# Reordering the expert stage, the second projection and the fold between two attentions

**Profiler page.** How to read it: one execution, slowest core, us unless ns; L and a number is a source line. 1 busy time by engine, 2 the same in 40 slices (tenths; PEclk the granted TensorE clock), 3 DMA queues, 4 the chain that set the end, 5 groups by cost and what they waited for, 6 DMA issues and landing times.

```text
span 464.1 us, 6196 instructions; the slowest of 8 cores (457.6 to 464.1 us)
## 1 busy us (share of the span) xinstructions
PE 418.0 (90%) x2246; PEld 214.6 (46%) x2246; DVE 340.2 (73%) x553; ACT 258.4 (56%) x499; POOL 87.3 (19%) x153
## 2 busy tenths in 40 slices
PE   7799869999999999999999898989999999999992
PEld 3575633333333333334437776765367433333341
DVE  5578657888989898985454876875976898994343
ACT  2634247778787777776762253043211677777850
POOL 6324320000313040400220333122100000101111
PEclk9889879999999999999999998999989999999996
DMA  6105461624140101030002000000000000000000
GB/s 169 40 25 138 102 138 25 114 84 127 29 116 5 48 6 45 12 108 6 0 1 79 1 1 0 1 1 1 3 0 6 0 6 0 6 0 7 11 24 11
DMA packets 16530, 17.36 MB, mean 37 GB/s; under 512 B 5930, under 2 KB 12644, under 8 KB 16500
## 3 DMA queue, kind: packets, MB, share of 16 engines
q1 hardware_dynamic: 16116, 16.84, 13.8%
q10 hardware_dynamic: 224, 0.07, 0.1%
q0 software_dynamic: 160, 0.05, 0.0%
HBM read 12.48 MB, written 4.33 MB: 36 GB/s over the span
## 4 chain that ended last, share of the span: by engine, by line
PE 65%; DVE 14%; ACT 10%; DMA 4%; issue 3%; POOL 2%; SPq 0%; ACTq 0%; POOLq 0%; DVEq 0%
PE psum L938 19%; PE psum L966 17%; ACT scratch L894 9%; DVE minus_max L854 6%; PE psum L916 4%; PE psum L586 3%; PE psum L672 3%; PE psum L1287 3%; PE psum L1683 2%; PE psum L1288 2%; PE psum L1289 2%; PE psum L1243 2%; DMA max_parts<-max_parts 2%; DMA x_res<-in_x 1%; PE psum L929 1%
## 5 line engine op out<-in xcount | busy, mean ns | idle before, releaser
L854 DVE TENSOR_REDUCE minus_max<-psum 128x1 f32<-128x1024 f32 x192 | 225.7, 1218 | 42.3 <-PE psum L916 41.8
L894 ACT ACTIVATE scratch<-psum 128x512 f32<-128x512 f32 x384 | 199.3, 608 | 66.3 <-PE psum L966 66.1
L938 PE MATMUL psum<-scratch,v_blocks 128*32 128x512 f32 x768 | 104.0, 614 | 2.7 <-ACT scratch L904 1.1
L966 PE MATMUL psum<-q_stack,k_stack 50*128 50x512 f32 x256 | 90.6, 457 | 14.9 <-ACT scratch L894 9.9
L916 PE MATMUL psum<-k_stack,q_stack 48*128 48x512 f32 x256 | 92.8, 466 | 4.0 <-DMA q_stack<-q_rows 1.9
L966 PEld LDWEIGHTS psum<-q_stack,k_stack 50*128 50x128 f32 x256 | 40.9, 188 | 83.0 <-ACT scratch L894 63.4
L966 PE MATMUL psum<-k_stack 50*128 50x512 f32 x128 | 42.9, 452 | 4.4 <-ACT scratch L894 3.1
L916 PEld LDWEIGHTS psum<-k_stack,q_stack 48*128 48x128 f32 x256 | 40.0, 188 | 10.1 <-DVE minus_max L854 3.8
L916 PE MATMUL psum<-k_stack 48*128 48x512 f32 x128 | 42.7, 455 | 0.2 <-DVE minus_max L854 0.2
L840 POOL TENSOR_TENSOR max_parts<-turned,zeros 128x32 fp32r<-128x32 f32 x12 | 3.0, 250 | 180.7 <-DVE turned L859 180.7
L966 PEld LDWEIGHTS psum<-k_stack 50*128 50x128 f32 x128 | 19.0, 184 | 35.3 <-ACT scratch L894 28.2
(11 more groups left out here) (190 smaller groups left out, 443.6 us busy)
## 6 DMA issues: line engine op xcount, KB each, us to landing
expert_raw<-in_expert_w SPq DMA_DIRECT2D x8, 256.0 KB, 3.0
q_stack<-q_rows SPq DMA_DIRECT2D x14, 128.0 KB, 3.6
k_stack<-k_rows SPq DMA_DIRECT2D x6, 256.0 KB, 4.5
q_rows<-staging SPq DMA_DIRECT2D x6, 256.0 KB
x_res<-in_x SPq DMA_DIRECT2D x4, 256.0 KB, 4.3
k_rows<-staging SPq DMA_DIRECT2D x4, 256.0 KB
q_stack<-q_rows SPq DMA_DIRECT2D x14, 64.0 KB, 3.2
scratch<-in_wq SPq DMA_DIRECT2D x1, 896.0 KB, 4.6
```

The costliest lines, as they stand in the source:

```text
L854: dve.tensor_reduce(m.minus_max[:, par, unit:unit + 1], m.psum[:, bank:bank + 2, :], AX.XY, ALU.max, negate=True).then_inc(self.item_done, 1)
L894: act.activation(self.probs[s % self.P_SLOTS][:, h, :], m.psum[:, self.st_bank(r, i)[0], :], ACT.Exp, scale=SCALE).then_inc(self.exp_done, 1)
L938: ins = pe.matmul(m.psum[h * VW:(h + 1) * VW, self.PV_BANK, :], self.values(r, s, h), self.probs[s % self.P_SLOTS][:, h, :], start=(s == 0 ...
L966: pe.matmul(m.psum[:, bank, :], self.keys(rows, r, h // 2, slice(s * P, (s + 1) * P)), self.queries(rows, r, h // 2, slice(0, HQ)), start= ...
```

**Starting point.**

| what | value |
|---|---|
| median of 3 runs | 465.89 us (465.37 to 466.41) |
| profiled execution | 466.0 us, span 464.1 us |
| spans of the cores | 457.6 to 464.1 us |
| PE busy | 418.0 us (90%) |
| DVE busy | 340.2 us (73%) |
| ACT busy | 258.4 us (56%) |
| expert sets on PE | 243.6 to 310.1 us |
| second projection up to the first item | 310.2 to 324.9 us |
| maxima of half 0 complete and turned by DVE | at 350.97 us |
| items up to the first score of half 0 | 324.9 to 362.2 us |

**Computes.**

```python
x = L0_attn_x                                             # (4, 1024, 256), 16 heads of 16
x = x + _layernorm(_L0_attn_ref(_layernorm(x), ...))      # softmax attention, Wout, own residual
x = x + _layernorm(_L0_ffn_ref(_layernorm(x), ...))       # gate over 8 experts + 2 nulls, top 2
x = x + _layernorm(_L1_attn_ref(_layernorm(x), ...))      # 16 query heads, one shared key/value head
x = x + _layernorm(_L1_ffn_ref(_layernorm(x), ...))       # real(ifft(fft(x) @ w)) + bias
...
expert_out = einsum('td,edh->teh', x, expert_w) + expert_b
out = einsum('te,teh->th', combine_w, expert_out)         # combine_w: the two normalised gate weights
```

**Change tried.** Expert stage: for pairs 1 to 3 the two tiles of set 0 stand before and behind the turn of the weights, the output product of the pair after next stands ahead of the biases, x is turned behind set 1, and set 2 precedes the gates. ScalarE copies the turned z and the turned weights of the next pair ahead of that pair's period and normalises u ahead of the exponentials; VectorE takes the gate logits behind set 2. GpSimd computes the second projection's reciprocal roots ahead of an addition. The first turn of the second projection stands ahead of the last expert set. Second projection: four query units instead of three stand ahead of the items, VectorE adds the first rows before it centres, ScalarE takes signed rows before it normalises, and a warm-up matmul is gone. Items: the seven warm-up matmuls of places 8 to 10 are gone, the values of chunk 1 move to place 4, and the 24 fold steps run over places 5 to 10, 14 of them behind place 7. All loads of the first maxima are issued by SyncE, and the fold's third copy is waited for at the third score.

```diff
@@ -790,7 +790,7 @@
             if 0 <= r + 1 < self.halves:
                 if not self.by_pool(r):
                     self.store_max(sp, r)
-                    self.load_max(sp, r, (1,) if r == -1 else (1, 0))
+                    self.load_max(sp, r, (1, 0))
                 else:
                     self.hooks.sync_stored(sp, r)
             self.hooks.sync(sp, self, r)
@@ -1215,12 +1215,12 @@
                 take_rstd(1, self.y_stats, self.y_rstd, p, p < self.PAIRS)
             if self.has(p + 2):
                 bring(p + 2)
+            if p == self.PAIRS - 1:
+                follow.take_rstd(pool, 0)
             if self.has(p - 1) and p < self.PAIRS:
                 pool.wait_ge(self.y_normal, p)
                 last = self.x_pair(p - 1)
                 pool.tensor_tensor(last, last, self.yn, ALU.add).then_inc(self.y_added, 1)
-            if p == self.PAIRS - 1:
-                follow.take_rstd(pool, 0)
 
     def turn(self, pe, bank, src):
         for k in range(KC):
@@ -1274,9 +1274,9 @@
                             self.m.expert_b[:, :], start=True, stop=True)
         ins.then_inc(self.bias_full, 1)
 
-    def experts(self, pe, p, s):
+    def experts(self, pe, p, s, tiles=(0, 1)):
         m, par = self.m, p % 2
-        for t in range(2):
+        for t in tiles:
             ge(pe, self.added, 4 * (self.SETS * p + s - 2) + 3 + t if self.SETS * p + s >= 2 else 0)
             if s == 0 and t == 0:
                 pe.wait_ge(self.low_ready, p + 1)
@@ -1315,34 +1315,36 @@
 
     def tensor(self, pe, attention, follow):
 
-        for p in self.periods():
-            now, first = self.has(p), p == 0
+        for p in range(self.PAIRS):
+            first, ahead = p == 0, self.has(p + 2)
             if first:
                 self.biases(pe, p)
                 self.experts(pe, p, 1)
                 pe.wait_ge(attention.out_done, attention.halves)
-            if self.has(p + 2):
+            if ahead:
                 self.turn_z(pe, p + 2)
-            if now and not first:
+            if first:
+                self.turn_x(pe, p + 1)
+                self.product_u(pe, p + 2)
+            else:
+                self.experts(pe, p, 0, (0,))
                 self.turn_weights(pe, p)
-                self.experts(pe, p, 0)
+                self.experts(pe, p, 0, (1,))
+                if ahead:
+                    self.product_u(pe, p + 2)
                 self.biases(pe, p)
-            if self.has(p + 2):
-                self.product_u(pe, p + 2)
-            if self.has(p + 1):
-                self.turn_x(pe, p + 1)
-            if now:
-                self.experts(pe, p, 2 if first else 1)
+                self.experts(pe, p, 1)
+                if self.has(p + 1):
+                    self.turn_x(pe, p + 1)
+            self.experts(pe, p, 2)
             if self.has(p + 1):
                 self.gates(pe, p + 1)
-            if now:
-                for s in range(3 if first else 2, self.SETS):
-                    self.experts(pe, p, s)
-            if p == self.PAIRS - 1:
+            else:
                 pe.wait_ge(self.u_ready, self.PAIRS)
                 follow.turn(pe, 0)
-                pe.wait_ge(self.wt_ready, self.PAIRS)
-                follow.keys(pe, 0)
+            self.experts(pe, p, 3)
+        pe.wait_ge(self.wt_ready, self.PAIRS)
+        follow.keys(pe, 0)
         pe.wait_ge(self.bias_ready, self.PAIRS)
         pe.wait_ge(self.added, 4 * self.SETS * self.PAIRS - 4)
 
@@ -1423,18 +1425,21 @@
         ge(act, self.added, 4 * self.SETS * (p - 1))
         act.copy(self.flat(self.y_bias[p % 2]), self.m.psum[:, self.XT_BANK, :]).then_inc(self.bias_ready, 1)
 
+    def copy_weights(self, act, p):
+        act.wait_ge(self.wt_full, p + 1)
+        ge(act, self.bias_full, p - 1)
+        act.copy(self.wt[:, p % 2, :, :].rearrange("e t q -> e (t q)"),
+                 self.m.psum[0:EXPERTS, self.GATE_BANK, P:3 * P]).then_inc(self.wt_ready, 1)
+
     def scalar(self, act, follow):
         m = self.m
         for p in self.periods():
-            par, nxt = p % 2, (p + 1) % 2
-            if self.has(p):
-                act.wait_ge(self.wt_full, p + 1)
-                ge(act, self.bias_full, p - 1)
-                act.copy(self.wt[:, par, :, :].rearrange("e t q -> e (t q)"),
-                         m.psum[0:EXPERTS, self.GATE_BANK, P:3 * P]).then_inc(self.wt_ready, 1)
+            nxt = (p + 1) % 2
+            if p == 0:
+                self.copy_weights(act, p)
             if p == 0:
                 self.copy_biases(act, p)
-            if self.has(p + 2):
+            if p == 0:
                 self.copy_zt(act, p + 2)
                 self.first_norm(act, p + 2)
             if self.has(p) and p > 0:
@@ -1448,10 +1453,16 @@
                 act.wait_ge(self.y_rstd, p)
                 ge(act, self.y_added, p - 1)
                 self.normalise(act, 1, self.yn, self.y[nxt]).then_inc(self.y_normal, 1)
+            if self.has(p + 2):
+                self.u_norm(act, p + 2)
             if self.has(p + 1):
                 self.exponentials(act, p + 1)
+                if self.has(p + 3):
+                    self.copy_zt(act, p + 3)
+                self.copy_weights(act, p + 1)
+                if self.has(p + 3):
+                    self.first_norm(act, p + 3)
             if self.has(p + 2):
-                self.u_norm(act, p + 2)
                 self.x1_norm(act, p + 2)
             if p == self.PAIRS - 1:
                 follow.normalise(act, 0, range(CHUNK))
@@ -1575,15 +1586,14 @@
                 add_experts(p, range(0, 2 if p == 0 else 1))
             if ahead:
                 self.add_u(dve, p + 2)
-            if self.has(p + 1):
-                self.split_low(dve, p + 1)
             if now and p > 0:
                 add_experts(p, range(1, 2))
             if self.has(p + 1):
-                self.gate_logits(dve, p + 1)
+                self.split_low(dve, p + 1)
             if now:
                 add_experts(p, range(2, 3))
             if self.has(p + 1):
+                self.gate_logits(dve, p + 1)
                 self.gate_weights(dve, p + 1)
             if ahead:
                 self.x1_statistics(dve, p + 2)
@@ -1615,9 +1625,9 @@
 
     Q_BANK, V_BANKS = 4, (1, 4)
     UNITS = HPS * OWN_TILES
-    FIRST_UNITS = 3
-    ROWS_ORDER = (("k", 0), ("q", 0), ("q", 1), ("k", 1)) + tuple(("q", n) for n in range(2, UNITS))
-    DVE_TILES, WARM_BANK = 2, 2
+    FIRST_UNITS = 4
+    ROWS_ORDER = (("k", 0), ("q", 0), ("q", 1), ("q", 2), ("k", 1)) + tuple(("q", n) for n in range(3, UNITS))
+    DVE_TILES = 2
 
     def __init__(self, nc, m, sig, io, experts):
         self.nc, self.m, self.sig, self.io, self.experts = nc, m, sig, io, experts
@@ -1664,13 +1674,14 @@
 
     def wait_values(self, pe):
 
-        pe.wait_ge(self.v_copied, CHUNKS)
+        pe.wait_ge(self.fold.copied, 3)
 
     def wait_free(self, pe):
 
         pe.wait_ge(self.rows.done, len(self.ROWS_ORDER))
         pe.wait_ge(self.sig.ones_loaded1, 32)
-        pe.wait_ge(self.fold.copied, 3)
+        pe.wait_ge(self.v_copied, CHUNKS)
+        pe.wait_ge(self.fold.copied, 2)
 
 
     def queries(self, pe, n):
@@ -1768,12 +1779,13 @@
 
     def vector(self, dve):
         self.statistics(dve, 1, (2, 3))
-        self.centre(dve, 1, range(self.DVE_TILES))
         self.add_rows(dve, "k", 0)
         self.add_rows(dve, "q", 0)
+        self.centre(dve, 1, range(self.DVE_TILES))
+        self.add_rows(dve, "q", 1)
         dve.wait_ge(self.xt_full, CHUNKS)
         dve.tensor_copy(self.m.xt1[1][:, 1, :], self.m.psum[:, self.xt_bank(1) + 1, :]).then_inc(self.xt_half, 1)
-        self.add_rows(dve, "q", 1)
+        self.add_rows(dve, "q", 2)
         self.add_rows(dve, "k", 1)
 
     def copy_xt(self, act, c):
@@ -1785,13 +1797,14 @@
             act.copy(self.m.xt1[c][:, 0, :], self.m.psum[:, bank, :]).then_inc(self.xt_copied, 1)
 
     def scalar(self, act):
-        self.normalise(act, 1, range(self.DVE_TILES, CHUNK))
         self.take_signed(act, "q", 0)
         self.take_signed(act, "q", 1)
+        self.normalise(act, 1, range(self.DVE_TILES, CHUNK))
         self.copy_values(act, 0)
         self.copy_xt(act, 1)
+        self.take_signed(act, "q", 2)
         self.take_signed(act, "k", 1)
-        self.take_signed(act, "q", 2)
+        self.take_signed(act, "q", 3)
 
     def turn(self, pe, c):
         m = self.m
@@ -1817,26 +1830,23 @@
         self.queries(pe, 0)
         self.queries(pe, 1)
         self.values(pe, 0, range(CHUNK))
+        self.queries(pe, 2)
         pe.wait_ge(self.experts.added, 4 * Experts.SETS * Experts.PAIRS)
         self.turn(pe, 1)
-        self.keep_warm(pe)
         self.keys(pe, 1)
-        self.queries(pe, 2)
+        self.queries(pe, 3)
         pe.wait_ge(self.v_copied, 1)
 
-    def keep_warm(self, pe):
-        pe.matmul(self.m.psum[:, self.WARM_BANK, 0:D], self.m.ident[:, :], self.m.x[:, 0, :], start=True, stop=True)
-
 
```

(13 more changed lines are left out.)

**After the run.** Change in run time: -1.4%.

The changed kernel took 459.63 us (median of 4 runs, 457.16 to 462.22) against 465.63 us before (465.32 to 466.41), ratio 0.9861 with an interval of 0.9816 to 0.9906: 6.0 us faster. A second measurement, with its own runs of before, gave 462.11 us against 466.37, ratio 0.9895 (0.9819 to 0.9972), 4.3 us faster. It is faster both times, and its runs spread wider than those of before. A few disturbed runs are left out of the ratios and means.

The account below looks back on a forecast made before the run. The prediction took TensorE to bound the kernel where the change acts. Expert stage 2.9 plus projection and items 5.1 made 8.0 us, with 0.6 for the clock: 457.3 us, 8 times in 10 between 453.8 and 461.3.

Parts of the forecast that it names:

- Expert stage: Between the two attentions: three listed TensorE waits, 1.8 + 1.3 + 0.8 = 3.9 us, filled; moved turn costs 1.0; net gain 2.9 us.
- The fourth query unit: Second projection: a query unit of 1.9 us leaves the items for the 11 us VectorE, GpSimd and ScalarE chain of waits.
- The removed warm matmuls: Behind the items: the warm matmuls go, saving 0.4 + 0.9 + 1.9 = 3.2 us.
- The maxima do not become a wait: Ahead of the first score: maxima land 7 to 8 us behind their turn, just covered by about 9 us of TensorE work.
- The sum for projection and items: Second projection and items: query unit 1.9 us and warm matmuls 3.2 us, together 5.1 us gained.
- The clock: Fewer TensorE gaps may return part of the matmuls run at half clock, such as the fold's start; 0.6 us added.
- 93 to 99% of each stretch: Between the two attentions: TensorE's claimed busy share, its idle time being a few waits of the expert stage.
- The way to the other side: TensorE waits ahead of the first score, attention enters at lower clock, VectorE's chain stalls expert sets: 468 us; chance slower 0.05.

**Why the prediction was right in direction and range, and its gain too large.**

The forecast was 8.6 us faster, from 465.9 to 457.3 us; measured were 6.0 us (465.63 to 459.63), and 4.3 us in a second measurement.

**The main cause of the gain** is that TensorE no longer waits in the expert stage. From the first expert product to the end of the last, the stage took 65.2 us in the mean of the cores before and 60.5 after; with the new expert order alone, everything behind it unchanged, it took 60.4 us on every core and the kernel was 3.4 us faster (ratio 0.9927, interval 0.9888 to 0.9967). The rest comes from the items, 36.5 to 33.9 us. The fourth query unit and the fold's new places keep both gains from being given back at half clock.

**Expert stage, forecast 3.9 us of waits less 1.0 us for a moved turn, net 2.9 us: too small.** The three groups of waits (for the gate weights, for their copy and for the copied biases) did vanish. A fourth, for the copied z, shrank by 0.5 us and was not counted. Cores at full clock gained 64.35 - 60.40 = 3.95 us though the stage now holds a turn of 0.9 us more. Four of eight cores also had a stretch of some 3.3 us at half clock here, right behind two of these waits, which cost them 1.5 us, and 2.2 on one; after the change one core had 0.7 us of it left. The mean gain is 4.7 us.

**The fourth query unit, forecast to be free in the shadow of the last normalisation: right, and worth more than its 1.9 us.** From the end of the experts to the first item it took 14.77 us before and 14.83 after on a core at full clock. Once a turn has moved ahead of the last expert set, TensorE would wait 2.2 us for the normalised last pair. With three units ahead, the values of chunk 1 a place later and all else changed, that wait appeared, the clock was at 0.50 for more than 6 us on one core, and the projection took 17.5 us in the mean instead of 15.0 and the items 34.4 instead of 33.9.

**The removed warm matmuls, forecast 3.2 us: nearly right as a price.** Put back, they lengthened the items by 2.4 to 2.7 us.

**The maxima do not become a wait: right in that nothing waited.** On one core they were turned at 339.50 us, the last load was issued by 344.70, and the first score followed the last fold step without a gap:

```profile
341.93 2.77 SPq L823 DMA_DIRECT2D k_stack<-max_parts  x4
...
348.30 1.03 PE L672 MATMUL psum<-dft_sin,nb_t 128*128 128x256 f32 x4
349.26 0.49 PE L966 MATMUL psum<-k_stack 50*128 50x512 f32 x1
```

When the load landed is in no row shown, so the forecast's 7 to 8 us for it stays untested, and so does the move of all these loads to SyncE.

**The sum for projection and items, 1.9 us for the query unit and 3.2 us for the warm matmuls, 5.1 us together: the step that failed.** Measured were 2.3 us in the mean, and 2.8 us on cores at full clock (35.60 to 32.75 in the items, the projection 0.06 longer). The forecast read the items as a stretch in which TensorE works without a gap, and so called all work taken from it time. But VectorE sets the pace in more than half of it, and the waits do not show as gaps: the same four products of a pair of items take 0.67 us where TensorE is the pace and 1.0 to 1.3 us where it is not. In six places before and five after, a place takes 2.92 us, of which VectorE's two maxima are 2.35 and the added rows some 0.6, while TensorE has only about 2.6 us of products. VectorE's work in the items is 29.0 us before and 28.9 after.

These two rows, of a core at full clock before and one after, are the first place that fold steps follow:

```profile
343.08 1.03 PE L916 MATMUL psum<-k_stack 48*128 48x512 f32 x4
330.44 1.04 PE L916 MATMUL psum<-k_stack 48*128 48x512 f32 x4
```

From the first item to there the time fell from 17.46 to 14.54 us, one place of VectorE's less. From there to the first score it stayed, 18.14 and 18.21 us, although 3.4 us of warm matmuls had gone. Six places stand in this part after the change where five stood before. They take 18.21 us, where their items and fold steps at full speed would take an estimated 15.6 (6 times 0.67 and 24 times 0.48 us, from the timeline's rows): the difference of 2.6 us is read as time at VectorE's pace, since the rows of items are the ones that grew.

**The clock, forecast 0.6 us of gain: smaller.** It gave back some 0.8 us in the experts, but seven of eight cores have a half-clock stretch in the items after the change, costing 1.0 us on most and 2.3 on two, where four of eight had one of 1.7 us before. With one slow projection that takes some 0.5 us away again, so some 0.3 us of mean gain is left (estimated from the stage means less the lengths at full clock). That fewer gaps return the clock held for the experts and not for the items. The forecast's "93 to 99% of each stretch" also left out the projection, where TensorE was busy 13.07 of 14.77 us, 88%.

**The slowest core.** The mean core gained 7 us in the three stages; the time is that of the slowest, and where a slow stretch falls differs from core to core and run to run, ahead of the experts too. The changed kernel took between 457.2 and 463.5 us in its runs.

**The way to the other side** was sketched as a wait ahead of the first score and an attention entered at half clock, 468 us. It did not happen, but it lies next door: with only the fold steps put back at their old places, and no warm matmuls, the second attention took 106.4 us instead of 102.1 and the kernel was as slow as before (ratio 1.0013). The wait there was for VectorE's maxima and not for the load. A fold spread over every place does what the warm matmuls did, with work that is needed.

**What to carry to other kernels.**

When a reorder removes a wait, look at what the engine does two stages on: here a gain of 4.8 us in one stage became 3.4 in the kernel until real work filled the next wait. Where two engines alternate, count each place as the longer of the two; work taken from the one that is not the pace is not time. An engine shown busy without a gap can still be paced by another: compare the length of the same instructions in different places. Work that can go anywhere is best spread so that no place is left with only what the other engine paces, both to leave out dummy matmuls and to keep the clock up.

**What the runs showed of the hardware.**

- The clock has two levels in these records. A matmul of 512 columns follows the one before it after 0.23 us at a granted clock of 1.00 and after 0.43 at 0.50, that is 2.4 and 1.2 GHz. The Trainium skill, page "TensorE: Matmul & The Clock Gate", Part 1, states 215.7 and 426.7 ns for back-to-back products of this width; the trace agrees within 0.02 us.
- In the kernel with three query units ahead, a wait of 2.2 us beside a stretch of narrow products was followed by half clock, with TensorE busy without a gap from 312 to 318 us. The key and query products of that stretch took 3.73 and 3.19 us where 1.94 and 1.88 are usual, 3.1 us more. So a short wait can cost more behind it than it lasts. The page "TensorE: Matmul & The Clock Gate" of the Trainium skill says in Part 1 that "the default state is throttled, and activity releases the throttle"; the fall behind a nearly idle 2 us and the return at about 318 us are in line with it, the case of the next point is not.
- Not expected: on one core of the kernel with the old fold places the clock stayed at 0.50 from 356 to 376 us though TensorE was shown busy for 19.74 of these 20 us. It came back only at about 379 us. A busy share near one in the profile did not bring the clock back sooner there; why is open.
- The stage lengths fall on a few values, the same on all cores and kernels that share the code (experts 60.4 us, projection 14.83 us). Such values show a change of half a microsecond that the total time, with 5 us of scatter, doesn't.
